# New tables of turns for four streams, and pairs of RWKV scans joined into one scan of 256 steps

## The chip, the cores and the metric

The program runs on one core of one Trainium2 chip. Its time is the device time of one execution in microseconds (us). Before the change three executions took 2016.50, 2019.72 and 2025.91 us, median 2019.72.

## The reference

Sixteen sequences of 128 tokens with 256 channels go through four layers in a row: an RWKV block, a perceiver layer (cross attention over 256 keys and an MLP), a decoder layer (self attention, cross attention and an MLP), and a second RWKV block with other weights. All of it is fp32. The heart of an RWKV block is a recurrence over the tokens, for 32 heads of 8 by 8 numbers:

```
def step(s, rkvw):
    r_t, k_t, v_t, w_t = rkvw
    a = k_t[..., :, None] * v_t[..., None, :]
    out = jnp.einsum('bhi,bhij->bhj', r_t, u * a + s)
    s = a + w_t[..., :, None] * s
    return (s, out)
```

with `w = exp(-exp(time_decay + tanh(xw @ td_w1) @ td_w2))`. Around it stand a layer norm, five mixings of each token with the one before it, four projections, a norm over each head of 8, a gate, an output projection and a second part with two projections, a squared relu and a sigmoid gate.

## The kernel before

Channels lie on the 128 partitions in two halves (`NC_` = 2, index c), tokens along the free axis. One sequence is a group (`GB` = 1). Four streams, 0 to 3, each have buffers of their own and work on a group each; a loop is one layer, with four rounds of four groups, so there are four loops (RWKV0, PERCEIVER, DECODER, RWKV1) of four rounds. Round 0 of a loop is written out, rounds 1 to 3 are the body of a hardware loop.

Each engine runs the same programs of steps: an RWKV group has 24 steps, a perceiver group 16, a decoder group 29. A step issues what its engine has to do for it, and then yields. `in_turns` takes the steps of the four streams in the order of a string of digits, `TURNS`, one string for each loop: a digit is one step of that stream. `BEHIND` says how many steps of a group are left for the next round, so streams 2 and 3 finish a group while streams 0 and 1 have begun the next. The two RWKV loops share one string, `MIXING`. All five engines follow the same string, each engine is a queue in order, and semaphores join them. A digit that follows soon on the same digit leaves little work of other streams between two steps that depend on each other. `BankRing` walks the same order and deals out the eight banks of PSUM in a ring (a tile of four banks is aligned to four), so the order also decides which earlier tile has to be read before a new one may be filled.

The names that matter, in an RWKV group. Step 7 to 9: the projections `k`, `td1`; `v`, `td2`; `r`, `g`. ScalarE copies k, v, r out, makes `e1` by Exp, and `ws`, the decays, by Exp (L1129). GpSimd makes `vlo` (L1642) and `ruk` = r * k (L1648). Step 10: TensorE's `bonus` (waits for `ruk`) and the first two tiles `vb.c.j`, which copy the rows of v to all partitions; steps 11 to 13 the other six tiles. For each of these eight tiles (c = 0, 1; j = 0 to 3) VectorE multiplies k by v into two of the eight 128-token rows of `kv[c]` (L1349), and scans the two rows (L1360, with `ws` as the factor). `ws` is 0 at token 0, so a scan starts there from what the row holds, the state. After j = 3 GpSimd multiplies `kv[0]` by r (L1652), VectorE `kv[1]` (L1366). Step 14: `y`, TensorE sums `kv[0]` and then `kv[1]` over rows, each half waiting for its product. Step 15: `gmean` (needs L1372 of VectorE), step 16: `gvar` (needs a Square), after it ScalarE's Sqrt; step 17: `gscale`; step 18: `wo`.

In the decoder the scores `ds` are masked (L1523, L1525 VectorE, L1684, L1687 GpSimd), their maximum is taken (L1514) and subtracted (L1516), and TensorE transposes them (`dt`, L1023) for ScalarE's Exp. In the perceiver `ps` are scores, L1464 takes their maximum, and `pt` are the scores again, transposed, in four banks.

All matmuls but the transposes stand in the trace under L702, and all activations under L1062.

## Time and profile before

| | |
|---|---|
| three executions, us | 2016.50, 2019.72, 2025.91 |
| the profiled execution, us | 2025.3 |
| its span, us | 2023.5 |
| mean granted clock of TensorE | 0.898 |
| busy: TensorE / VectorE / ScalarE / GpSimd, us | 1731.3 / 1155.7 / 827.3 / 503.7 |

The span runs from the first to the last instruction, and 1.8 us of the profiled execution lie outside it. TensorE is busy for 86% of it. A busy time counts how long instructions of an engine were under way; an engine can be free of work and still be waited for. What counts is which wait ends last at a place, so the rows below give waits of single places as well as sums.

### The profile page before, as it was taken

To read this page: it belongs to the slowest core of one execution; us is meant where nothing else is said; L and a number is where in the kernel's file an instruction comes from. 1 tells how busy PE (TensorE), PEld (TensorE's weight loads), DVE (VectorE), ACT (ScalarE), POOL (GpSimd) and SP (SyncE) were. 2 spreads that over 40 slices of the span, in tenths; PEclk is the share of its full clock that TensorE was granted. 3 is DMA by queue.
4 is the path that set the end of the run, shared out by engine and by line. 5 is a ranking of instruction groups with operands and counts; after the bars stand their busy time and mean duration, and the time that the engine had idled before them with its cause. 6 is when DMAs were issued, how large, how long until landed. Compare 5 with 4: busy or idle time off the path is not lost.

```text
span 2023.5 us, 44849 instructions
## 1 busy us (share of the span) xinstructions
PE 1731.3 (86%) x16416; PEld 1518.8 (75%) x16416; DVE 1155.7 (57%) x2470; ACT 827.3 (41%) x2043; POOL 503.7 (25%) x484
## 2 busy tenths in 40 slices
PE   5889798987799898997889889898887798898988
PEld 4777686876688787886878778787776587776867
DVE  2857659385344444444675857747634638567394
ACT  2243241422245444455556555455522243232423
POOL 1424143241000000001342423514312214142240
PEclk9798797988899999999999999989986788797988
DMA  4000000001110101000200000000000000000000
GB/s 153 1 20 4 7 17 7 18 1 32 72 53 7 34 7 33 5 23 14 79 1 25 15 15 25 1 15 18 7 6 3 7 15 4 13 12 7 18 1 11
DMA packets 33336, 40.78 MB, mean 20 GB/s; under 512 B 7776, under 2 KB 32480, under 8 KB 32608
## 3 DMA queue, kind: packets, MB, share of 16 engines
q1 hardware_dynamic: 33120, 37.76, 5.7%
q8 instruction: 152, 2.49, 0.5%
q14 instruction: 64, 0.52, 0.1%
HBM read 29.36 MB, written 8.39 MB: 19 GB/s over the span
## 4 chain that ended last, share of the span: by engine, by line
PE 52%; issue 21%; DVE 18%; POOL 3%; ACT 3%; DMA 1%; DVEq 1%; SPq 0%; POOLq 0%; ACTq 0%
PE ps L702 48%; DVE arena L1360 4%; DVE arena L1349 3%; ACT arena L1062 2%; PE ps L1023 2%; DVE mx L1514 2%; DVE arena L1328 1%; POOL rs L1623 1%; POOL arena L1652 1%; DVE arena L1525 1%; PE ps L887 1%; DVE arena L1516 1%; DVE arena L1319 1%; DVE arena L1523 1%; DVE arena L1464 1%
## 5 line engine op out<-in xcount | busy, mean ns | idle before, releaser
L702 PE MATMUL ps<-arena,wa 128*128 128x128 f32 (+4 forms) x3968 | 540.0, 298 | 31.2 <-POOL arena L1648 13.8
L702 PEld LDWEIGHTS ps<-arena,wa 128*128 128x128 f32 (+4 forms) x3968 | 493.3, 203 | 64.1 <-issue 29.7
L702 PE MATMUL ps<-arena,wb 128*128 128x128 f32 (+3 forms) x3584 | 503.8, 302 | 26.1 <-POOL arena L1648 10.4
L702 PEld LDWEIGHTS ps<-arena,wb 128*128 128x128 f32 (+3 forms) x3584 | 456.3, 206 | 57.8 <-issue 24.6
L1062 ACT ACTIVATE arena<-ps 128x256 f32<-128x256 f32 (+5 forms) x480 | 261.8, 558 | 492.8 <-PE ps L702 373.8
L1623 POOL TENSOR_TENSOR rs<-sd,cst 128x1 f32<-128x1 f32 x128 | 84.0, 656 | 937.1 <-ACT sd L1062 936.4
L1360 DVE TENSOR_TENSOR_SCAN arena<-arena 128x128 f32<-128x128 f32 x512 | 229.4, 489 | 8.8
L702 PE MATMUL ps<-arena 128*32 128x128 f32 (+2 forms) x3584 | 146.4, 301 | 20.7 <-issue 11.4
L1633 POOL TENSOR_TENSOR arena<-arena 128x256 f32<-128x256 f32 x160 | 119.2, 763 | 123.6 <-DVE arena L1328 122.9
L702 PEld LDWEIGHTS ps<-arena 128*32 128x32 f32 (+1 forms) x3584 | 110.3, 144 | 45.9 <-issue 29.6
L1062 ACT ACTIVATE sq<-xc 128x256 f32<-128x256 f32 x128 | 53.3, 416 | 222.2 <-DVE xc L1290 188.2
L702 PEld LDWEIGHTS ps<-cst,sq 128*128 128x128 f32 x640 | 97.9, 220 | 60.2 <-issue 23.2
L702 PE MATMUL ps<-cst,sq 128*128 128x1 f32 (+1 forms) x640 | 102.5, 271 | 32.4 <-issue 9.9
L702 PE MATMUL ps<-arena,cst 128*32 128x256 f32 (+1 forms) x640 | 78.8, 460 | 56.1 <-DVE arena L1366 37.6
L1062 ACT ACT_TABLE_LOAD x90 | 115.5, 1283 | 5.0 <-issue 3.4
L1652 POOL TENSOR_TENSOR arena<-arena 128x1024 f32<-128x1024 f32 x32 | 75.5, 2358 | 152.4 <-DVE arena L1360 152.4
L1349 DVE TENSOR_TENSOR arena<-arena,ps 128x254 f32<-128x254 f32 x256 | 101.9, 398 | 15.5 <-PE ps L702 12.8
L1062 ACT ACTIVATE sd<-ps,cst 128x1 f32<-128x1 f32 (+1 forms) x160 | 42.3, 266 | 165.4 <-PE ps L702 164.7
L1023 PE MATMUL ps<-cst,arena 128*128 128x128 f32 x512 | 72.6, 288 | 39.6 <-DVE arena L1516 28.1
L702 PEld LDWEIGHTS ps<-arena,cst 128*32 128x32 f32 (+1 forms) x640 | 35.9, 149 | 81.9 <-DVE arena L1366 51.1
L1062 ACT ACTIVATE arena<-ps,wb 128x128 f32<-128x128 f32 x224 | 69.5, 369 | 64.2 <-DVE arena L1455 47.4
L1023 PEld LDWEIGHTS ps<-cst,arena 128*128 128x128 f32 x512 | 59.1, 147 | 48.5 <-issue 37.0
(106 smaller groups left out, 2244.8 us busy)
## 6 DMA issues: line engine op xcount, KB each, us to landing
between<-X SPq DMA_DIRECT2D x48, 128.0 KB, 1.7
xin<-between SPq DMA_DIRECT2D x48, 128.0 KB, 2.1
wa<-in_dec SPq DMA_DIRECT2D x1, 4369.0 KB, 14.3
cin<-in_ctx SPq DMA_DIRECT2D x32, 128.0 KB, 2.2
wb<-in_perc SPq DMA_DIRECT2D x1, 3723.0 KB, 18.7
wa<-in_rwkv SPq DMA_DIRECT2D x1, 2672.0 KB, 9.4
wb<-in_rwkv SPq DMA_DIRECT2D x1, 2672.0 KB, 9.5
xin<-in_x SPq DMA_DIRECT2D x16, 128.0 KB, 2.0
```

Of the source, the lines that this page charges most:

```text
L702: return pe.matmul(o, lhsT, rhs, start=start, stop=stop, skip_group_check=True)
L887: m = pe.transpose(o[:, t], ca[:, t], const("ident"))
L1023: m = pe.transpose(o[:, n // 4, (n % 4) * T:(n % 4 + 1) * T], q.tt[:, NH // 2 * u + n, :], const("ident"))
L1062: return nc.scalar.activation(o, i, fn, **kw)
L1319: V.tensor_tensor(q.sx, q.xap[:, :, 0:T], xa, ALU.subtract).then_inc(q.shifted.sem, 1)
L1328: m = V.scalar_tensor_tensor(by_row(q.tmp[n % 2][:, c]), by_row(pair(h, q, f"maa.{n}")[:, c]), vec(w, R, "maa", 2 * n + c), sxc(c), ALU.ad ...
L1349: V.tensor_tensor(q.kv[c][:, j::4].rearrange("p j (b t) -> p j b t", b=GB)[:, :, :, 1:T], by_row(q.kk[h.loop][:, c])[:, :, 0:T - 1].rearra ...
L1360: m = V.tensor_tensor_scan(q.kv[c][:, s], q.ws[:, c].rearrange("p b t -> p (b t)"), q.kv[c][:, s], 0.0, ALU.mult, ALU.add)
L1514: V.tensor_reduce(half(q.mx, u), half(q.tt, u), AX.X, ALU.max).then_inc(q.max_ready.sem, 1)
L1623: G.tensor_tensor(q.rs[:, 0:1], q.sd[:, 0:1], const("mhalf", w=1), ALU.pow).then_inc(q.inverted.sem, 1)
L1633: G.tensor_tensor(rows(q.xf[n]), rows(q.tmp[n % 2]), q.xap[:, :, 1:T + 1], ALU.add).then_inc(q.xf_ready.sem, 1)
L1652: G.tensor_tensor(q.kv[0], q.kv[0], wide(q.rr[:, 0], S8), ALU.mult).then_inc(q.r_state[0].sem, 1)
```

## The change

The three strings of turns are new (the RWKV loops again share one). The number of steps and of digits is the same. In the decoder's string no digit followed directly on itself before; six do now, and digits that recur with one other between them went from 8 to 16. In the RWKV string these counts go from 4 to 6 and from 13 to 9, in the perceiver's from 3 to 2 and from 10 to 11.

The rows of `kv` are laid out anew: rows 2j and 2j + 1 now hold what rows j and j + 4 held, so the two rows of a tile lie side by side. One scan of 256 steps takes the place of two of 128; its factors are `ws` written twice in a row (with 0 at both places of token 0, where the second row starts over). The buffer `ws` is twice as long, its Exp writes 2 x 2 x 127 elements in place of 2 x 127 and its Memset four in place of two. The other edits follow the layout: `y` reads two neighbouring rows, and the state is placed in the new order.

```
-MIXING = ("312032102103210323103201023121303201032321020231130310213332012013210210301312203120321032103120")
+MIXING = ("310210321032021300021320321320230311032011320120123312013021233103231201323101201203201323132310")
...
-    ("321203103210321032103210323012103201321021032310321032102130321031203210210323102031203123103231"
-     "02103210321032103210"),
+         ("231230130210210132012332300132132031020103213013020123012132130102310232103322102031023132010132"
+          "30233110212102303120"),
...
-                q.ws = cut(NC_, GB, T)
+                q.ws = cut(NC_, 2, T)
...
-                        m = mm(o[RH * j:RH * (j + 1)], const("down", c, RH), q.kv[c][:, j::4, :], start=(c == 0),
+                        m = mm(o[RH * j:RH * (j + 1)], const("down", c, RH), q.kv[c][:, 2 * j:2 * j + 2, :], start=(c == 0),
...
-                f(q.ws[:, :, :, 1:T].rearrange("p c b t -> p (c b) t"), q.e1[:, :, 0:T - 1], ACT.Exp,
+                f(q.ws[:, :, :, 1:T],
+                  q.e1[:, :, 0:T - 1].rearrange("p (c o) t -> p c o t", o=1).to_broadcast([P, NC_, 2, T - 1]), ACT.Exp,
                   scale=-1.0).then_inc(q.decay.sem, 1)
...
-                            q.kv[c][:, j::4].rearrange("p j (b t) -> p j b t", b=GB)[:, :, :, 1:T],
+                            q.kv[c][:, 2 * j:2 * j + 2].rearrange("p j (b t) -> p j b t", b=GB)[:, :, :, 1:T],
...
-                        for s in (j, j + 4):
-                            m = V.tensor_tensor_scan(q.kv[c][:, s], q.ws[:, c].rearrange("p b t -> p (b t)"),
-                                                     q.kv[c][:, s], 0.0, ALU.mult, ALU.add)
+                        both = q.kv[c][:, 2 * j:2 * j + 2].rearrange("p j t -> p (j t)")
+                        m = V.tensor_tensor_scan(both, q.ws[:, c].rearrange("p g t -> p (g t)"), both, 0.0, ALU.mult,
+                                                 ALU.add)
```

Two places of the new order. The first is VectorE's queue in the body of RWKV0's loop, from the last multiplication of stream 1's `gscale` (L1384, in the changed kernel L1385) to the product of stream 2's second half (L1366, now L1367); `arena_2` is stream 2's buffer, and a SCALAR_TENSOR_TENSOR of L1360 is a scan. Before:

```order
L1384 TENSOR_TENSOR arena_1<-arena_1,ps 128x256
L1386 REGISTER_ALU
L1348 REGISTER_ALU
L1349 TENSOR_TENSOR arena_2<-arena_2,ps 128x2x127
L1356 REGISTER_ALU
L1360 SCALAR_TENSOR_TENSOR arena_2<-arena_2 128x128 x2
...
L1366 TENSOR_TENSOR arena_2<-arena_2 128x1024
```

Now, the whole of it:

```order
L1385 TENSOR_TENSOR arena_1<-arena_1,ps 128x256
L1387 REGISTER_ALU
L1349 REGISTER_ALU
L1350 TENSOR_TENSOR arena_2<-arena_2,ps 128x2x127
L1357 REGISTER_ALU
L1361 SCALAR_TENSOR_TENSOR arena_2<-arena_2 128x256
L1349 REGISTER_ALU
L1350 TENSOR_TENSOR arena_2<-arena_2,ps 128x2x127
L1357 REGISTER_ALU
L1361 SCALAR_TENSOR_TENSOR arena_2<-arena_2 128x256
L1367 TENSOR_TENSOR arena_2<-arena_2 128x1024
```

Before, the four rows from L1348 to L1360 stood there four times (all of c = 1); now twice, and the other two multiplications and scans of stream 2 stand further ahead, before stream 3's and before `X_0`.

The second place is ScalarE's queue in the same loop body, around the Sqrt for stream 0's `gvar` (`sd_0`, 128x32); `arena_3<-ps,wa` are the two Exp that make stream 3's `e1`, and the row with `arena_3` alone makes its `ws`. Before:

```order
L1062 ACTIVATE arena_3<-ps 128x256
L1142 REGISTER_ALU
L1062 ACT_TABLE_LOAD
L1062 ACTIVATE sd_0<-ps,cst 128x32
L1139 REGISTER_ALU
L1062 ACTIVATE sq_1<-arena_1 128x256
```

Now:

```order
L1062 ACTIVATE arena_3<-ps 64x128
L1143 REGISTER_ALU
L1062 ACT_TABLE_LOAD
L1062 ACTIVATE sd_0<-ps,cst 128x32
L1121 REGISTER_ALU
L1062 ACTIVATE vhi_3<-ps 128x256
L1062 ACTIVATE arena_3<-ps 128x256
L1124 REGISTER_ALU
L1062 ACT_TABLE_LOAD
L1062 ACTIVATE arena_3<-ps,wa 128x128 x2
L1129 REGISTER_ALU
L1062 ACTIVATE arena_3<-arena_3 128x4x127
```

Stream 0's Sqrt now stands ahead of stream 3's Exp, so a table is loaded before it and another behind it. The body of an RWKV loop has 6 table loads in place of 4; over the whole execution it is 106 in place of 90.

## Rows read from the trace of the kernel before

**Rows 1.** The page: busy time, share and instructions; then tenths in 40 slices.

```profile
PE 1731.3 (86%) x16416; PEld 1518.8 (75%) x16416; DVE 1155.7 (57%) x2470; ACT 827.3 (41%) x2043; POOL 503.7 (25%) x484
...
DVE  2857659385344444444675857747634638567394
...
PEclk9798797988899999999999999989986788797988
```

**Rows 2.** Stretches, one round of RWKV0, perceiver, decoder each: busy us, granted clock.

```profile
core 0: us, PE busy (x) PEld busy (x) DVE busy (x) ACT busy (x) POOL busy (x), PEclk, DMA share, GB/s
...
131.00:253.00 122.00, 105.58 (x811) 89.75 (x810) 77.42 (x196) 40.77 (x120) 37.17 (x44) 0.85 0.04 11
...
711.00:820.00 109.00, 99.15 (x1216) 89.29 (x1215) 42.17 (x80) 51.15 (x101) 2.20 (x4) 0.97 0.07 19
...
1199.00:1336.00 137.00, 119.81 (x1277) 110.56 (x1277) 86.71 (x128) 73.24 (x171) 48.96 (x28) 0.93 0.05 15
```

**Rows 3.** Waits of TensorE over the span: us in total, times, longest us.

```profile
PE ps L702 <- DVE arena L1366: 37.6, 14, 4.6
PE ps L1023 <- DVE arena L1516: 28.1, 21, 3.2
PE ps L702 <- POOL arena L1648: 24.2, 11, 3.4
PE ps L702 <- issue: 23.6, 14, 3.7
```

**Rows 4.** Waits of TensorE in round 1 of RWKV0, 131 to 253 us.

```profile
PE ps L702 <- DVE arena L1366: 5.7, 2, 4.6
PE ps L702 <- POOL arena L1648: 3.3, 1, 3.3
PE ps L702 <- DVE arena L1372: 2.5, 2, 1.6
PE ps L702 <- issue: 2.4, 1, 2.4
```

**Rows 5.** Timeline before stream 2's `y`: start us, us, engine, line, [idle before].

```profile
216.09 0.71 PE L702 MATMUL ps<-X,cst 128*128 128x128 f32 x4
...
217.28 2.36 POOL L1652 TENSOR_TENSOR arena<-arena 128x1024 f32<-128x1024 f32 x1 [4.70 <-DVE arena L1360]
...
217.57 2.05 PE L702 MATMUL ps<-arena,wa 128*128 128x128 f32 x16 [0.34 <-DVE arena L1384]
...
218.22 2.02 DVE L1360 TENSOR_TENSOR_SCAN arena<-arena 128x128 f32<-128x128 f32 x2
...
220.16 0.39 DVE L1349 TENSOR_TENSOR arena<-arena,ps 128x254 f32<-128x254 f32 x1
220.58 0.74 DVE L1360 TENSOR_TENSOR_SCAN arena<-arena 128x128 f32<-128x128 f32 x2
221.24 0.39 DVE L1349 TENSOR_TENSOR arena<-arena,ps 128x254 f32<-128x254 f32 x1
...
223.52 1.23 DVE L1366 TENSOR_TENSOR arena<-arena 128x1024 f32<-128x1024 f32 x1
224.66 0.41 DVE L1290 TENSOR_TENSOR xc<-X,ps 128x256 f32<-128x256 f32 x1
...
224.80 1.08 PE L702 MATMUL ps<-arena,cst 128*32 128x256 f32 x8 [4.61 <-DVE arena L1366]
```

**Rows 6.** Timeline before stream 1's `bonus` in the same round.

```profile
176.55 2.35 POOL L1652 TENSOR_TENSOR arena<-arena 128x1024 f32<-128x1024 f32 x1 [1.76 <-DVE arena L1360]
...
176.88 2.29 DVE L1319 TENSOR_TENSOR arena<-arena 128x256 f32<-128x256 f32 x1
...
181.19 0.68 PE L702 MATMUL ps<-arena,wa 128*128 128x128 f32 x4 [3.26 <-POOL arena L1648]
```

**Rows 7.** The scan's line: duration ns min/median/max; then its group on the page.

```profile
L1360 DVE TENSOR_TENSOR_SCAN arena<-arena x512: 391/424/2359, 56.9 to 1983.5; 128x128 f32<-128x128 f32 x171
...
L1360 DVE TENSOR_TENSOR_SCAN arena<-arena 128x128 f32<-128x128 f32 x512 | 229.4, 489 | 8.8
```

**Rows 8.** ScalarE: the Exp of `ws`, and a table load before a Sqrt.

```profile
175.40 0.41 ACT L1062 ACTIVATE arena<-arena 128x254 f32<-128x254 f32 x1
...
243.48 1.28 ACT L1062 ACT_TABLE_LOAD   x1
246.25 0.29 ACT L1062 ACTIVATE sd<-ps,cst 128x32 f32<-128x32 f32 x1 [1.48 <-PE ps L702]
```

**Rows 9.** Waits of TensorE in round 2 of the decoder, 1198 to 1336 us.

```profile
PE ps L1023 <- DVE arena L1516: 6.4, 5, 2.0
PE ps L702 <- ACT arena L1062: 3.1, 7, 0.7
```

**Rows 10.** Wait of TensorE in round 1 of the perceiver, 600 to 711 us.

```profile
PE ps L702 <- issue: 5.2, 2, 3.7
```

More of the change, by code:

```diff
@@ L41 @@
 MASKED = -1e30
-MIXING = ("312032102103210323103201023121303201032321020231130310213332012013210210301312203120321032103120")
+MIXING = ("310210321032021300321020321320230311032011320120123312013021233103231201323101201201203320132310")
 TURNS = (MIXING,
-    ("3210132023123002103213113020312032103021302320321010321131032021"),
-    ("321203103210321032103210323012103201321021032310321032102130321031203210210323102031203123103231"
-     "02103210321032103210"),
-    MIXING)
+         ("3210321303231200102313201210213032132013022132313010130201203201"),
+         ("231230130210210132012332300132132031020103213013020123012132130102310232103322102031023132010132"
+          "30233110212102303120"),
+         MIXING)
 BEHIND = ((0, 2, 6, 8), (0, 2, 8, 10), (0, 2, 8, 10), (0, 2, 6, 8))
@@ L1100, in rwkv @@
                     a = 2 * NC_ * GB + c * GB * S8
-                    f(q.kv[c].rearrange("p j (b t) -> p j b t", b=GB)[:, :, :, 0],
-                      q.st[:, a:a + GB * S8].rearrange("p (j b) -> p j b", b=GB), ACT.Copy).then_inc(
+                    f(q.kv[c].rearrange("p (j g) t -> p g j t", g=2)[:, :, :, 0],
+                      q.st[:, a:a + S8].rearrange("p (g j) -> p g j", g=2), ACT.Copy).then_inc(
                         q.s0_placed.sem, 1)
```

## The prediction

> **What bounds the kernel now.** I read the page's busy shares first, then the waits of TensorE, then the rounds one by one, and last the timeline at the places where TensorE stood. TensorE is busy for 86% of the span [rows 1], so it is the bound, and all the others matter only where they make it wait. Its idle time is 2023.5 - 1731.3 = 292 us, of which about 20 are the start. The rest is many short waits in a fixed pattern. By stage [rows 2]: in a round of RWKV0 TensorE is busy 105.6 of 122 us, in a round of the perceiver 99.2 of 109, of the decoder 119.8 of 137; that leaves 16, 10 and 17 us a round. With eight RWKV rounds (the two loops run the same order) and four of each other kind, the RWKV rounds hold the most. There VectorE is busy 77 of 122 us, and the page's slices show it in bursts of 8 and 9 tenths [rows 1]. Also there the granted clock is 0.85 against 0.93 to 0.97 in the other two [rows 2]: TensorE's matmuls themselves go slower in the stage in which it waits most.
>
> TensorE's longest waits of the whole span are on L1366 (37.6 us), VectorE's product in front of the second half of `y`; then L1516 (28.1) in the decoder, L1648 (24.2), the `ruk` in front of `bonus`, and 23.6 us that no instruction explains [rows 3]. In one RWKV round the reader is to see four entries that make 13.9 of the 16 us [rows 4]: 5.7 on L1366 (4.6 for stream 2, so 1.1 for stream 1), 3.3 on L1648 (stream 1), 2.5 on L1372 (two `gmean`), 2.4 called issue (stream 3's `gvar`, behind a Sqrt's wait in the same queue).
>
> **The scans.** A VectorE operation on two SBUF inputs takes 0.41 us for 256 elements and 1.23 for 1024 [rows 5], so 1.07 ns an element on a fixed 0.14 us. A scan of 128 takes 0.424 [rows 7]: less 0.14, 0.284 for 128 elements, 2.2 ns each. A scan of 256 should then take 0.14 + 0.57 = 0.71 us, where the pair took 0.74 from first start to last end [rows 5]. That is 0.03 us for each of 256 pairs, 8 us of VectorE. If the scan's own fixed part is larger, more: at most 0.74 - 0.42 = 0.32 a pair, 82 us, at least nothing. I take 0.04, 10 us.
>
> The Trainium skill ("DVE: opcode table, instruction layouts, handler registers and perf-mode slots", section Datapath and trigger behaviour) says that the built-in scan runs at half throughput, since each element waits for the one before it. The row's 2.2 ns against 1.07 for the other operations agrees; at full throughput a scan of 256 would be expected near 0.41 and the change would save some 80 us of VectorE.
>
> There is a second part: the pairs' mean, 0.489 an instruction, lies above the median of 0.424 [rows 7]; over 512 it is 33 us of waiting inside the scans. The timeline shows how: GpSimd's L1652 runs from 217.28 to 219.64, and the two scans that start at 218.22 take 2.02 us in place of 0.74; in the same way L1319 took 2.29 us beside another L1652, from 176.88 [rows 5, 6]. One scan in place of two can be caught once in place of twice. That is worth between 0 and 33 us of VectorE; I take 8. All of this is VectorE's time; of it only what lies in front of a wait of TensorE counts, about four scans before each of the two waits on L1366 in a round, 4 x 0.04 x 2 = 0.3 us. It is inside the RWKV sum below.
>
> The skill's page "SBUF — State Buffer", section SBUF: two separate sides, has a rule that speaks against the joined scan: VectorE with two SBUF inputs and GpSimd share a port pair that one instruction holds to its end. L1319's 2.29 us beside L1652's 2.35 agrees [rows 6]. By it a GpSimd instruction that comes up behind a scan waits for up to 0.7 us where it waited for up to 0.42; with `vlo` and `ruk` both caught that is 0.6 us more in front of a `bonus`, 8 x 0.6 = 5 us in all.
>
> **The RWKV turns (taken: -4 a round).** Stream 2's `y`: before, VectorE had four multiplications and four pairs of scans (each 0.42 + 0.66 = 1.08 us from start to start, 220.16 to 221.24) and the product (1.2) behind L1384, 5.5 us in all, while TensorE had little to do: `vb` (0.4), stream 0's mean (0.7), `vb`, stream 1's `wo` (2.05) and `y`'s first half (0.6). It waited 4.6 us, 1.3 of them by L1652 holding the scans, so 3.3 by the order alone [rows 5]. Now two of the four groups stand there, and two are further ahead: 2.1 us less. I put this wait at 1.0 us, from 3.3 to 4.6: -3. Stream 1's `y` waited 1.1; in the new order two TensorE steps more lie in front of it and VectorE's queue is nearly empty there: -1.1. Stream 1's `bonus` waited 3.3 because GpSimd's queue held L1652 of stream 0 ahead of four operations for `ruk`, the last behind L1319's held 2.29 us [rows 6]; now L1652 of stream 0 comes before stream 1's `k`, with three steps of other streams more in between: -3.3. Against this stream 0's `bonus` has 1.8 us of other work in front of it (5.2 before) and needs some 2.7: +1. Sum -6.4. The string is as irregular as the old one (six doubled digits for four), and intervals before `gmean` and `gvar` of streams 1 to 3 are shorter (1.0 to 1.8 us of other work before `gvar`, from 1.6 to 3.4): I give back 2.4, so -4. Bounds: all four entries gone, -14; all four kept and the new ones added, +4. For eight rounds -32.
>
> **The decays and the table loads (taken: +4).** The Exp of `ws` writes twice the elements: 0.41 us now [rows 8], so between nothing and 0.41 more, 32 times, 0 to 13 us of ScalarE. It is hidden by ScalarE's being busy 41 of 122 us, and VectorE needs `ws` only behind three other steps. Without cover it lies ahead of the copy of r and so of `ruk`. I take nothing. The two more table loads a round at 1.28 us [rows 8] are 16 x 1.28 = 20.5 us of ScalarE. The load before the Sqrt runs while ScalarE waits for `gvar` anyway, as in rows 8, where it ended 1.48 us before its Sqrt could begin. The one behind it stands in front of stream 3's Exp, its copy of r and its `ruk`. I take 0.5 us a round, +4; bounds 0 and +20.5.
>
> **The decoder (taken: +8).** Here VectorE's softmax sets the waits, 6.4 us a round on L1516 and 3.1 on ScalarE [rows 9]. The new string gives stream 0 and 3 more work in front of `dt` for cross attention (8 us from 6), but takes it from `ds` of three streams (1.0, 0.9 and 1.8 us from 1.7, 2.1 and 3.0), and has six doubled steps, where nothing covers the way over another engine and back. +2 a round, bounds -4 and +6, times four.
>
> **The perceiver (taken: -4).** Its largest wait is 5.2 us at `pt` of stream 3, called issue [rows 10]; no instruction of another engine ends near it, and it stands where three short-matmul steps follow each other. In the new order `down` of another stream (3.7 us of large matmuls) stands between them. It may go, and may come back where `pc` of streams 0 and 1 now touch. -1 a round, bounds -5 and +5, times four.
>
> **The sum.** -32 + 4 + 8 - 4 = -24 us on the profiled execution's 2025.3, so 2001. That execution lies 5.6 us above the median of 2019.7; the same -24 on the median is 1996.
>
> **Rivals.** (1) The decoder and the perceiver lose what RWKV gains. Its place is the doubled and nearly doubled digits: 16 recurrences at a distance of two where there were 8. For it: in the decoder VectorE is busy 87 of 137 us [rows 2] and each softmax comes in pieces of 1.2 us, so a short interval seldom finds it free. Against it: the waits on L1516 are few and short. It decides when the decoder gains more than 5 us of wait a round: +6 x 4, the perceiver +4 x 4, table loads fully in view +12, RWKV only -2.5 x 8: +32, 2052; with half of these, near 2035. (2) The waits only move: the four entries shrink, but `gmean`, `gvar` and `bonus` of other streams take their place; RWKV -1.5 x 8, the loads +4, the decoder +4: -4, 2016. For it: the old string too had most of its intervals covered and still left 14 us. (3) The clock helps: with 4 to 6 us less of waiting in a round the granted clock of RWKV goes from 0.85 towards the 0.95 of the perceiver, and TensorE's 105 us of work shrink by some 3 to 5: -60, 1960. Against it: the decoder's 0.93 to 0.97 comes with as much idle time a round as RWKV has. (4) The joined scan costs more than its pair, if long scans go slower: an element at 2.2 ns gives no reason for it; I count it under the slower side.
>
> **How the numbers follow.** My forecast 0.45, its own range 1978 to 2010. Rival 3: 0.16. Rival 2: 0.18. Rival 1, with 4: 0.21. A measurement of this kernel can tell about 0.5%, 10 us, from no change. Faster by over 0.5% (below 2009.6): the forecast nearly whole, rival 3 and a little of rival 2: 0.61. Within: 0.19. Slower (above 2029.8): most of rival 1: 0.20. The range reaches to rival 3 below and to the middle of rival 1 above: 1962 to 2034.
>
> **What would show it.** In the changed profile: the scan's line at 256 instructions with a median near 0.70 us, VectorE's busy total down by 15 to 20; TensorE's waits on L1367 (L1366 before) under 20 us in place of 37.6, on L1649 (`ruk`) under 15; 106 table loads; RWKV rounds of 116 to 118 us in place of 120 to 122, at a granted clock of 0.86 to 0.88; decoder rounds of 138 to 140. I am wrong if RWKV rounds keep their length, or if the decoder's grow by over 4 us, or if the perceiver's change by more than 4.

## The result, and the profile after

Four executions of the changed kernel took 1904.6 to 1913.5 us, median 1907.9; four of the kernel before on the same chip 2010.7 to 2025.9, median 2018.1. The ratio is 0.9445, 95% interval 0.9404 to 0.9485. The forecast was 1996, its range ended at 1962: the direction was right, the size a fifth of what came. The profiled execution took 1910.1, its span is 1908.3, at a granted clock of 0.936 against 0.898.

The page of the changed kernel, with the lines that answer to [rows 1, 7] (busy, share and instructions; then tenths in 40 slices; then groups with busy time and mean ns):

```profile
PE 1662.8 (87%) x16416; PEld 1465.2 (77%) x16416; DVE 1107.3 (58%) x2214; ACT 851.6 (45%) x2059; POOL 517.9 (27%) x484
...
DVE  2957666584534243444765755755754656758385
...
PEclk9899898989999999998999989989999789898999
...
L1361 DVE TENSOR_TENSOR_SCAN arena<-arena 128x256 f32<-128x256 f32 x256 | 192.1, 750 | 8.8
...
L1062 ACT ACT_TABLE_LOAD x106 | 136.0, 1283 | 8.6 <-issue 3.6
```

The reader is to see that the same 16,416 matmuls took 1731.3 us before and take 1662.8 now. Of the 115.2 us by which the span is shorter, 68.5 are TensorE's own busy time and 46.7 its idle time (292.2 to 245.5). Busy time multiplied by the mean clock is 1555 before and 1556 now, and between 1549 and 1566 in each experiment below that has these 16,416 matmuls. TensorE's work has not changed; it goes faster.

TensorE's waits over the span, against [rows 3]:

```profile
PE ps L702 <- ACT sq L1062: 22.7, 37, 2.2
PE ps L702 <- DVE rs L1381: 21.8, 9, 3.4
PE ps L702 <- issue: 21.5, 15, 2.9
PE ps L723 <- POOL rs L1624: 20.8, 11, 4.2
...
PE ps L1023 <- DVE arena L1517: 14.7, 8, 3.6
PE ps L702 <- POOL arena L1649: 12.4, 12, 1.4
```

The wait on the product ahead of `y` (37.6 before) is gone from the list, that on `ruk` halved. In their place stand waits for the Squares in ScalarE's queue (22.7 us, 9.9 before), `gscale`, which waits for a Reciprocal in VectorE's queue (L1381), and in the decoder the norms' `scale` behind GpSimd's queue (L1624).

One round of RWKV0, perceiver and decoder, against [rows 2] (length, busy us of TensorE, its weight loads, VectorE, ScalarE, GpSimd, then the clock):

```profile
225.00:333.00 108.00, 96.24 (x807) 83.70 (x806) 71.99 (x164) 44.04 (x123) 39.37 (x44) 0.92 0.04 12
540.00:647.00 107.00, 100.43 (x1213) 89.49 (x1212) 42.39 (x80) 50.92 (x100) 2.19 (x4) 0.97 0.06 19
1112.00:1254.00 142.00, 119.37 (x1252) 108.06 (x1244) 85.54 (x128) 73.60 (x170) 48.05 (x28) 0.94 0.05 15
```

RWKV's round lost 9 us of TensorE's busy time and some 5 of its idle time, at a clock of 0.92 for 0.85. The decoder's window has about the same work (1,252 matmuls for 1,277) and 5 us more of waiting. TensorE's waits in this decoder round, against [rows 9]:

```profile
PE ps L723 <- POOL rs L1624: 4.2, 1, 4.2
PE ps L1023 <- DVE arena L1517: 3.8, 2, 3.6
PE ps L702 <- ACT arena L1062: 2.4, 6, 0.5
PE ps L1023 <- issue: 2.2, 1, 2.2
```

The five short waits on L1516 became two, one of them of 3.6 us, and one of 4.2 came up at stream 1's norm. In the perceiver's round the 5.2 us called issue [rows 10] are 2.9.

By loop, from the first matmul of each loop's first group to that of the next loop's (us; one execution of each kernel):

| | RWKV0 | perceiver | decoder | RWKV1 |
|---|---|---|---|---|
| before | 471.7 | 432.8 | 547.4 | 551.7 |
| after | 422.8 | 414.6 | 565.6 | 485.3 |
| difference | -48.9 | -18.2 | +18.2 | -66.4 |

The six later RWKV rounds give 73.0 of this (119 to 122 us before, 107 to 109 now; RWKV1's last, which runs into the kernel's end, went from 138.5 to 126.8). The two rounds 0, where one layer's last steps run beside the next layer's first, give 42.3: RWKV1's went from 171.3 to 141.4, RWKV0's from 111.3 to 98.9. The perceiver's gave 11.8 of its 18.2; the decoder's grew by 5.3.

The same four loops as stretches (columns as above), before:

```profile
19.90:491.60 471.70, 407.69 (x3103) 342.98 (x3103) 309.46 (x781) 157.17 (x465) 148.30 (x174) 0.86 0.04 13
491.60:924.40 432.80, 387.21 (x4688) 347.91 (x4688) 173.29 (x331) 195.56 (x387) 8.79 (x16) 0.97 0.09 29
924.40:1471.80 547.40, 468.08 (x5161) 428.94 (x5161) 351.78 (x537) 296.33 (x679) 196.30 (x112) 0.96 0.06 19
1471.80:2023.50 551.70, 468.31 (x3466) 398.91 (x3466) 316.22 (x803) 176.53 (x511) 150.11 (x178) 0.82 0.03 9
```

and after:

```profile
20.00:442.80 422.80, 376.20 (x3103) 323.26 (x3103) 285.10 (x653) 169.69 (x473) 156.26 (x174) 0.92 0.05 14
442.80:857.40 414.60, 387.60 (x4753) 346.47 (x4753) 173.75 (x331) 195.00 (x388) 8.81 (x16) 0.98 0.09 31
857.40:1423.00 565.60, 479.68 (x5096) 434.27 (x5093) 348.85 (x535) 296.18 (x679) 196.60 (x112) 0.94 0.06 18
1423.00:1908.30 485.30, 419.30 (x3470) 361.14 (x3470) 294.67 (x677) 188.99 (x519) 156.03 (x178) 0.91 0.03 10
```

Length less TensorE's busy time is its idle time. So each loop's difference splits into idle time and TensorE's own time (us):

| | RWKV0 | perceiver | decoder | RWKV1 |
|---|---|---|---|---|
| idle, before | 64.0 | 45.6 | 79.3 | 83.4 |
| idle, after | 46.6 | 27.0 | 85.9 | 66.0 |
| difference in idle time | -17.4 | -18.6 | +6.6 | -17.4 |
| difference in busy time | -31.5 | +0.4 | +11.6 | -49.0 |

In the five steady RWKV rounds (RWKV0's 1 to 3, RWKV1's 1 and 2) the mean length fell from 120.5 to 108.2 us. 3.6 of these 12.3 are idle time (15.7 to 12.1); the other 8.7 are the same matmuls at a higher clock: 17 us of a round are at half clock (1.2 of 2.4 GHz) in place of 35.

### The profile page after: what moved, and what is told of

Its sections match the earlier page's. It is cut to its first block, busy times and chain, and to the rows that moved or that the text cites. A ratio compares the mean times of both kernels' runs of the same rounds, so it can differ in the third digit from the quotient of the medians.

```text
span 1908.3 us, 44551 instructions
## 1 busy us (share of the span) xinstructions
PE 1662.8 (87%) x16416; PEld 1465.2 (77%) x16416; DVE 1107.3 (58%) x2214; ACT 851.6 (45%) x2059; POOL 517.9 (27%) x484
## 4 chain that ended last, share of the span: by engine, by line
PE 64%; DVE 13%; issue 12%; ACT 5%; POOL 4%; DMA 1%; DVEq 1%; SPq 0%; POOLq 0%; ACTq 0%
PE ps L702 60%; ACT arena L1062 3%; PE ps L1023 3%; DVE arena L1350 2%; POOL arena L1634 2%; DVE arena L1361 1%; POOL arena L1688 1%; DVE arena L1517 1%; DVE mx L1515 1%; DVE arena L1465 1%; ACT sq L1062 1%; DVE arena L1329 1%; PE ps L887 1%; DVE X L1427 1%; PE ps L723 1%
## 5 line engine op out<-in xcount | busy, mean ns | idle before, releaser
L702 PE MATMUL ps<-arena,wa 128*128 128x128 f32 (+3 forms) x3968 | 521.7, 292 | 22.1 <-ACT arena L1062 9.3
L702 PEld LDWEIGHTS ps<-arena,wa 128*128 128x128 f32 (+3 forms) x3968 | 476.6, 198 | 51.1 <-issue 15.1
L702 PE MATMUL ps<-arena,wb 128*128 128x128 f32 (+3 forms) x3584 | 473.2, 291 | 20.9 <-POOL arena L1649 6.2
L702 PEld LDWEIGHTS ps<-arena,wb 128*128 128x128 f32 (+3 forms) x3584 | 427.4, 197 | 51.2 <-issue 22.9
L1624 POOL TENSOR_TENSOR rs<-sd,cst 128x1 f32<-128x1 f32 x128 | 83.8, 655 | 1004.8 <-ACT sd L1062 1004.8
L1361 DVE TENSOR_TENSOR_SCAN arena<-arena 128x256 f32<-128x256 f32 x256 | 192.1, 750 | 8.8
L702 PE MATMUL ps<-arena 128*32 128x128 f32 (+2 forms) x3584 | 144.9, 300 | 17.2 <-issue 6.2
L1634 POOL TENSOR_TENSOR arena<-arena 128x256 f32<-128x256 f32 x160 | 131.1, 838 | 37.3 <-DVE arena L1329 34.4
L702 PEld LDWEIGHTS ps<-cst,sq 128*128 128x128 f32 x640 | 88.6, 200 | 52.2 <-issue 31.6
L1653 POOL TENSOR_TENSOR arena<-arena 128x1024 f32<-128x1024 f32 x32 | 75.6, 2364 | 127.0 <-DVE arena L1361 127.0
L1297 DVE TENSOR_TENSOR arena<-xc,ps 128x256 f32<-128x256 f32 x112 | 46.7, 417 | 100.1 <-PE ps L723 100.0
L1062 ACT ACTIVATE arena<-arena,wa 128x128 f32<-128x128 f32 x160 | 70.1, 486 | 58.6 <-DVE arena L1297 58.5
L1517 DVE TENSOR_TENSOR arena<-arena,mx 128x1024 f32<-128x1024 f32 x64 | 90.0, 1407 | 2.2
```

Source lines behind the costliest of these rows:

```text
L702: return pe.matmul(o, lhsT, rhs, start=start, stop=stop, skip_group_check=True)
L1062: return nc.scalar.activation(o, i, fn, **kw)
L1297: V.tensor_tensor(dst, q.xc[:, :, :], wide(tile_of(h, q, f"scale{i}")[:, 0:N], NC_), ALU.mult).then_inc(q.dve_took.sem, 1)
L1361: m = V.tensor_tensor_scan(both, q.ws[:, c].rearrange("p g t -> p (g t)"), both, 0.0, ALU.mult, ALU.add)
L1517: V.tensor_tensor(half(q.tt, u), half(q.tt, u), inner(half(q.mx, u), T), ALU.subtract).then_inc(q.s_sub.sem, 1)
L1624: G.tensor_tensor(q.rs[:, 0:1], q.sd[:, 0:1], const("mhalf", w=1), ALU.pow).then_inc(q.inverted.sem, 1)
```

## Where a round of RWKV stands

Round 2 of RWKV0 before the change, cut at 293 us, where VectorE's burst begins (busy us of each engine and instructions, then the granted clock):

```profile
253.00:293.00 40.00, 39.26 (x344) 35.21 (x343) 17.97 (x52) 17.82 (x61) 13.74 (x20) 1.00 0.07 22
293.00:353.00 60.00, 46.90 (x348) 36.78 (x346) 56.33 (x134) 12.34 (x35) 21.85 (x21) 0.80 0.02 6
```

A third of the round is TensorE's: 98% busy at full clock. Half of it is VectorE's: 94% busy, and in it TensorE both waits and runs at a clock of 0.80. The prediction's one window of 122 us [rows 2] showed the mean of the two, 77 of 122, and hid this. The experiments ask three things: what VectorE's time is worth there, what TensorE's waits are worth, and which part of the new order counts.

## Experiments

Times are medians; each ratio is to the kernel before, run in turn on the same chip.

**1. The parts alone.** e1: the joined scans with the old strings. e2: the new strings with the old scans. e3: the changed kernel with the decoder's old string. e4: with the old strings of decoder and perceiver.

```
e1: TURNS = before's three strings       e2: q.ws, q.kv, scans = before's
e3: TURNS[DECODER] = before's            e4: TURNS[PERCEIVER], TURNS[DECODER] = before's
```

> The joined scans and the doubled decays alone, with the three old strings of turns. Theory A (the order did it): the scans are worth their 10 to 18 us of VectorE at most, part of it on the path: 2018 goes to 2005 to 2015, RWKV rounds stay at 118 to 122 us and their granted clock at 0.85 to 0.87. Theory B (the scans did it, because VectorE's bursts set TensorE's waits): 2018 goes to below 1960, RWKV rounds near 112 us.

> The three new strings alone, with the old scans in pairs. Theory A: nearly the changed kernel's time, 1912 to 1925, RWKV rounds of 109 to 111 us at a clock of 0.92 to 0.93. Theory B: 1950 or more.

> The changed kernel with the decoder's old string. The decoder's stretch grew by 18 us in the change (547 to 566). If its string did that by itself, this kernel takes 1888 to 1895, with 547 us for the decoder. If the decoder's stretch is longer because its neighbours overlap with it otherwise, the time stays at 1900 to 1915.

> The changed kernel with the old strings of both the perceiver and the decoder, so the RWKV string and the scans alone are new. If the perceiver's string is worth the 18 us by which its stretch shrank, this takes 18 us more than the kernel with only the decoder's old string, 1905 to 1912. If the 18 us came from the overlap with the RWKV loops, both take the same.

| | us | ratio, interval | RWKV0 / perceiver / decoder / RWKV1 |
|---|---|---|---|
| e1 | 2005.0 | 0.9914, 0.9884 to 0.9944 | 459.1 / 433.0 / 554.2 / 541.5 |
| e2 | 1932.9 | 0.9561, 0.9509 to 0.9612 | 435.3 / 415.0 / 566.0 / 491.3 |
| e3 | 1907.7 | 0.9441, 0.9388 to 0.9494 | 419.4 / 415.1 / 552.3 / 492.6 |
| e4 | 1936.8 | 0.9585, 0.9527 to 0.9644 | 423.9 / 435.0 / 563.1 / 492.5 |

The scans are worth 18 us alone (interval 11 to 23) and some 23 on top of the new strings (the changed kernel against e2, by the ratios); the strings make the rest. e2 lies above the 1912 to 1925 of its theory A, and e1's steady rounds took 115 to 118 us. The decoder's new string is worth nothing: e3 is as fast as the changed kernel. The perceiver's is worth 29 us next to the new RWKV string (e4 against e3; 18 were expected), 20 of them in the perceiver's loop and all of these in its round 0 (114.3 to 93.8). With the old RWKV string, the two together gave nothing (e13 below against e1). The strings act on each other where one loop runs into the next.

**2. VectorE's time, taken away.** Of the two scans of each pair only one runs in e10 (in the kernel before), and in e11 the joined scan does 128 of its 256 steps (in the changed kernel).

```
e10: -for s in (j, j + 4):        e11: -tensor_tensor_scan(both, ws[:, c] ..., both, ...)
     +for s in (j,):                   +tensor_tensor_scan(both[:, 0:T], ws[:, c, 0], both[:, 0:T], ...)
```

> The kernel before with only the first of each two scans; the second row of each pair stays an unscanned product, so y is another. VectorE loses 0.33 us x 32 = 10.6 us a round, nearly all of it in the stretch where it is saturated. Theory C: rounds shorter by 8 to 11 us, the whole by 65 to 85, 1935 to 1960. Theory D (TensorE's bound with single waits): at most the waits on L1366, 5 us a round, 1980 or more.

> The changed kernel with scans over the first 128 steps alone; the second row stays an unscanned product, so y is another. VectorE loses 0.27 us x 32 = 8.6 us a round. Theory C: in the new order VectorE's work is spread, so less of this comes back: 2 to 5 us a round, 1870 to 1892. If VectorE still sets the pace there as before: 1840 to 1860.

e10: 1935.6, ratio 0.9568 (0.9511 to 0.9625). VectorE's busy time fell by 100.0 us (1155.7 to 1055.7), the span by 87.6. e11: 1854.9, ratio 0.9173 (0.9131 to 0.9214). VectorE fell by 71.0, the span by 59.6. That is in the range for a VectorE that still sets the pace (1840 to 1860) and not in theory C's 1870 to 1892: its time is worth about as much in the new order as in the old. In both some 85% of the VectorE time taken away comes back as time of the kernel, though VectorE is busy for only 57% of the span. The two stretches of above in e10, cut at the same matmuls (the round begins 20 us earlier there):

```profile
233.30:273.30 40.00, 39.26 (x344) 35.20 (x343) 18.03 (x53) 17.82 (x61) 13.79 (x20) 1.00 0.08 22
273.30:321.80 48.50, 41.17 (x348) 32.24 (x347) 43.17 (x103) 12.67 (x35) 21.76 (x21) 0.91 0.03 7
```

The first stretch is as long as before. In the second VectorE has 43 us to do for 56, the same 348 matmuls are through in 48.5 us for 60, and the clock is 0.91 for 0.80. That last is a second gain, which comes along by itself: TensorE's busy time fell by 39.3 us over the span.

**3. TensorE's waits, filled or moved.** `busy` issues n matmuls of a constant into a tile that is about to be written. e5 and e8 put some ahead of the waits of the kernel before; in both they also change the sum in `y`, since they start a sum in other columns of its bank while its own is pending. e12 puts 26 a round where TensorE doesn't wait. e7 moves one digit, so that two of stream 2's scan groups come ahead of stream 3's.

```
+def busy(o, n):
+    for _ in range(n):
+        mm(o, const("mean"), const("ident"))
e5:  busy: bonus s1 8, y s1 3, y s2 9, gvar s3 6       e8: busy: y s2 9
e12: busy: mix s0 9, mix s1 9, fr s2 8
e7:  -...0103013122031...   +...0103012312031...
```

> The kernel before, with matmuls of constants whose result nothing reads, issued ahead of four waits of TensorE in each RWKV group round: 8 ahead of stream 1's wait for bonus, 3 and 9 ahead of the second half of y of streams 1 and 2, 6 ahead of stream 3's gvar. They add 26 matmuls of about 0.27 us a round and take no wait away. Clock theory (a wait of some us is followed by a stretch at half clock, and that costs as much again as the wait): the waits end when they ended, RWKV rounds fall from 120 to 112 to 116 us, the granted clock there rises from 0.85 to over 0.92, the whole from 2020 to 1965 to 1990. Waits-only theory (what the new order gave back was the waits themselves): no gain, 2015 to 2040.

> The kernel before with the 9 constant matmuls ahead of the second half of stream 2's y alone. Clock theory: the half-clock stretch behind this wait (17 us in round 1 of RWKV0, from 223 to 240 us) shortens or goes; the round falls by 3 to 5 us, the whole to 1985 to 2000. Waits-only theory: 2018 to 2030.

> The kernel before with 26 constant matmuls a round more, whose result is overwritten, in the stretch in which TensorE is busy for 97% of the time: 9 each in front of mix of streams 0 and 1, 8 in stream 2's fr. The same number in the stretch in which VectorE is saturated cost 0.2% with an interval that holds nothing. Theory C: here they cost their full time, 26 x 0.24 = 6 us a round, the whole 2065 to 2075. If TensorE's work counted alike everywhere, or nowhere, this would cost what the others did: 2020 to 2035.

> The kernel before with one digit of the RWKV string moved: stream 2's first step of its second half stands ahead of stream 3's vb step in place of two behind it, so that two of the four groups of multiplication and scans come earlier on VectorE, as in the new string. The prediction's reckoning: stream 2's wait before y's second half falls from 3.0 to 4.6 us to about 1 to 2.5, -2.1 a round; with the clock as much again: 2020 goes to 1985 to 2003. Rival: the groups of stream 3 that now stand behind move the wait to stream 3's gvar and y, and the time stays within 5 us.

| | us | ratio, interval |
|---|---|---|
| e5 | 2030.8 | 1.0023, 0.9999 to 1.0046 |
| e8 | 2020.7 | 0.9993, 0.9963 to 1.0023 |
| e12 | 2061.5 | 1.0180, 1.0139 to 1.0221 |
| e7 | 2021.8 | 0.9985, 0.9959 to 1.0012 |

26 more matmul operations a round cost 36 us where TensorE sets the pace (e12), and 5 in VectorE's stretch, an amount that can't be told from nothing (e5). They lifted the mean clock from 0.898 to 0.915 and won no time by it: TensorE's busy time grew by 30.9 us, and that took up what waits and clock gave. So e5 shows that waits can be filled there for nothing, not what the round would take without half clock. In e8 the wait of 4.6 us became 2.4, and that at stream 2's `gmean` went from 0.9 to 1.8. In e7 the wait ahead of stream 2's `y` fell from 4.6 to 1.2 us, and the round kept its length: 1.9 us stand at stream 1's `wo` (0.3 before) and 1.8 at stream 2's `gmean` (0.9 before). The wait moved: the waits on L1366 fell from 37.6 to 19.7 us over the span, but TensorE's idle time in the two RWKV loops only from 147.4 to 143.3. Shortening one wait is worth next to nothing in this stretch.

**4. An order of my own.** If VectorE's queue sets the length, any string that lets fewer multiplications and scans pile up in it should do. e9 is the kernel before with 14 digits of the RWKV string moved by that rule.

```
-312032102103210323103201023121303201032321020231130310213332012013210210301312203120321032103120
+312032102103210323103201023121303201032320120231013312133032121032010210301012210320133203123120
```

> The kernel before with another RWKV string, made from the old one by moving 14 digits by one to five places, by a single rule: walking down a round in the order, add VectorE's work of each step and take off TensorE's (durations of the trace), never below zero, and make the mean of this stock of VectorE work small, while no interval between two steps of a stream gets shorter than its shortest way over the other engines any more than in the old string. The mean falls from 3.18 us to 1.78 (the new string has 2.04, the string with one digit moved 3.20). Theory C (VectorE sets the pace for half of each RWKV round, from 293 to 353 us, where it is busy for 56.3 of 60 us; the string is worth what it takes from that stock): RWKV rounds fall from 120 to 108 to 113 us, the whole from 2022 to 1940 to 1970. Theory D (the new string gained through the single waits of TensorE or by something else that it happens to have): 2005 to 2040.

2014.6, ratio 0.9974 (0.9950 to 0.9998), which is theory D's range. The rule fails: steady rounds of 119 to 120 us, and the busy stretch only became longer and less dense (in round 2 of RWKV0 VectorE is busy for 60.8 of 70 us, where it was for 56.3 of 60). That VectorE's time counts (e10, e11) doesn't yet say which order saves any.

**5. Where in the string the gain lies.** The old and the new string give each stream the same number of steps up to digit 16, up to 69 and up to 96, so TensorE and VectorE have the same steps to do in each part of the two. By these marks a steady round has (TensorE's us between the marks; of it idle; of it at half clock; round 1 of RWKV0):

| steps | before | strings only (e2) | after |
|---|---|---|---|
| 1 to 16 | 14.9, 0.2, 0.0 | 15.1, 0.3, 0.0 | 15.1, 0.3, 0.0 |
| 17 to 55 | 45.9, 4.8, 3.7 | 47.4, 4.6, 6.8 | 45.1, 3.8, 3.4 |
| 56 to 69 | 18.7, 1.1, 6.5 | 14.6, 0.0, 0.0 | 14.6, 0.0, 0.0 |
| 70 to 96 | 40.6, 10.4, 23.9 | 34.3, 9.4, 13.7 | 32.3, 7.5, 13.7 |

Nearly all of this round's gain lies behind step 55, where most of the scans are; in the mean of the five steady rounds, by the same marks, it is 11.5 of 12.6 us. Four kernels splice the strings there, all with joined scans and the other two strings new: e13 has the old RWKV string, e14 the new order up to 55, e16 up to 69, e15 only from 70.

```
e14: new[:54] + "3" + old[55:]     e16: new[:69] + old[69:]     e15: old[:69] + new[69:]
```

> The changed kernel with the old string for the two RWKV loops; 54.9 us of its steady round of 117.5 should stand in its last 41 of 96 steps (in the kernel before 58.1, in the changed one 46.8). Both theories below: rounds of 117 to 118 us, all in all 1970 to 1980 us, which is the base for the three hybrids. The strings give every stream the same number of steps up to step 16, step 69 and step 96, and after one changed digit up to step 55, so they can be spliced there.

> The changed kernel, RWKV steps 1 to 55 in the new order, 56 to 96 in the old. Theory M (the new string brings work of VectorE ahead of the stretch in which VectorE paces the round; in the tables-only kernel VectorE does 2 us more in steps 17 to 55 and 4 us less after them): steps 56 to 96 take 3 to 5 us less than with the old string, rounds of 113 to 114, about 1945 us. Theory P (the order inside the last 27 steps decides, where VectorE's work stands in front of TensorE's steps): rounds of 117, within 10 us of the kernel with the old RWKV string.

> The changed kernel, RWKV steps 1 to 69 in the old order, 70 to 96 in the new. Theory P: the last 27 steps take 33 us in place of 39, rounds of 111 to 112, about 1925 us. Theory M: VectorE's work is not moved ahead, the stretch is as long as VectorE's work in it, rounds of 116 to 117, about 1968.

> The changed kernel, RWKV steps 1 to 69 in the new order, 70 to 96 in the old. Theory M: most of the gain, rounds of 110 to 111, about 1920 us. Theory P: steps 56 to 69 in 14.6 us in place of 16.3, the last 27 steps still 38 to 39, rounds of 115 to 116, about 1958. If neither half alone gives anything and only both together do, the two theories are both incomplete.

| | us | ratio, interval | 56 to 69 | 70 to 96 |
|---|---|---|---|---|
| e13 | 2006.2 | 0.9908, 0.9876 to 0.9939 | 17.2 | 38.6 |
| e14 | 1973.1 | 0.9775, 0.9710 to 0.9840 | 17.0 | 38.3 |
| e16 | 1960.6 | 0.9673, 0.9617 to 0.9730 | 14.6 | 38.0 |
| e15 | 1959.3 | 0.9681, 0.9629 to 0.9733 | 17.2 | 32.1 |
| after | 1907.9 | 0.9445, 0.9404 to 0.9485 | 14.6 | 32.5 |

(The last columns are of round 2.) The gains add: the new order of the first 69 steps brings 46 us and that of the last 27 brings 47, together 93 of the 98 between e13 and after. Inside a round the parts behind step 55 take nearly their own time whatever stands ahead of them, and the last part has the larger share (6.6 us of 10.5 in the mean of the five steady rounds).

The times themselves fit neither theory throughout. The base of both was wrong: e13 was put at 1970 to 1980 and came at 2006. Against e13 as it came, e15's -47 us is theory P's -50 and not M's -7, but e14's -33 and e16's -46 are nearer to M's -30 and -55 than to P's -10 and -17. Yet M's mechanism, that the steps behind 55 get shorter because VectorE's work is done ahead of them, isn't what e14 shows. In steps 56 to 69 of round 2 VectorE has 2.4 us less to do than in e13 (11.8 for 14.2), and they take as long. In the mean of the five steady rounds steps 56 to 96 take 54.4 us for 55.1, and the gain stands in steps 1 to 55, 60.3 for 63.0, with the same idle time (3.9) and 5.5 us of half clock for 11.2. Of e14's 33 us 11 lie in RWKV1's round 0 (159.6 to 148.7).

The last 27 steps of round 2 of RWKV0 in e13, cut where stream 2's `y` starts (columns as above):

```profile
319.90:334.20 14.30, 12.14 (x89) 9.86 (x88) 12.43 (x25) 1.09 (x4) 5.69 (x3) 0.76 0.05 12
334.20:358.60 24.40, 16.65 (x112) 12.48 (x111) 14.91 (x30) 7.79 (x17) 2.67 (x5) 0.72 0.03 7
```

The same in e15:

```profile
306.40:322.40 16.00, 12.11 (x85) 10.38 (x84) 14.58 (x31) 1.20 (x4) 5.79 (x3) 0.68 0.04 10
322.40:338.50 16.10, 11.34 (x115) 8.96 (x114) 11.80 (x24) 7.79 (x17) 2.55 (x4) 0.99 0.05 11
```

TensorE's busy time in these 27 steps fell from 28.8 to 23.5 us, so 5.3 of the 6.6 between the two lie in the matmuls themselves. One of them in e13 and in e15 (start us, us, engine, line, operation, [idle before]), the second half of stream 2's `y`:

```profile
339.26 1.08 PE L702 MATMUL ps<-arena,cst 128*32 128x256 f32 x8 [4.42 <-DVE arena L1367]
```

```profile
324.16 0.64 PE L702 MATMUL ps<-arena,cst 128*32 128x256 f32 x8 [1.09 <-DVE arena L1367]
```

VectorE's queue ahead of that `y`, in e13, has three groups between the product (L1367) and the last scan that GpSimd's L1653 held:

```profile
331.94 2.36 POOL L1653 TENSOR_TENSOR arena<-arena 128x1024 f32<-128x1024 f32 x1 [4.31 <-DVE arena L1361]
332.87 1.97 DVE L1361 TENSOR_TENSOR_SCAN arena<-arena 128x256 f32<-128x256 f32 x1
...
334.76 0.39 DVE L1350 TENSOR_TENSOR arena<-arena,ps 128x254 f32<-128x254 f32 x1
335.18 0.69 DVE L1361 TENSOR_TENSOR_SCAN arena<-arena 128x256 f32<-128x256 f32 x1
...
337.98 1.23 DVE L1367 TENSOR_TENSOR arena<-arena 128x1024 f32<-128x1024 f32 x1
```

In e15 `wo` (TensorE, 1.95 us) runs beside the last two, and the product follows 0.46 us behind the start of `y`:

```profile
320.55 1.95 PE L702 MATMUL ps<-arena,wa 128*128 128x128 f32 x16
320.81 1.00 DVE L1361 TENSOR_TENSOR_SCAN arena<-arena 128x256 f32<-128x256 f32 x1
321.73 0.39 DVE L1350 TENSOR_TENSOR arena<-arena,ps 128x254 f32<-128x254 f32 x1
322.15 0.69 DVE L1361 TENSOR_TENSOR_SCAN arena<-arena 128x256 f32<-128x256 f32 x1
...
322.88 1.23 DVE L1367 TENSOR_TENSOR arena<-arena 128x1024 f32<-128x1024 f32 x1
```

The same eight matmuls of `y` take 1.08 us behind a wait of 4.4, and 0.64 behind one of 1.1. In e13 half clock begins 1.2 us before that wait ends and lasts for 13.7. And now VectorE waits for TensorE; its longest wait in this window of e13, and the same wait in e15:

```profile
DVE arena L1377 <- PE ps L702: 5.7, 1, 5.7
```

```profile
DVE arena L1377 <- PE ps L702: 0.6, 1, 0.6
```

So the loss seems to feed itself: TensorE waits for VectorE, then works at half clock, and VectorE, which paces the stretch, runs dry. That is read from these rows; no run kept the order and changed the clock alone.

**6. What in the last 27 steps does it.** In the old order stream 0's `fk` (3.65 us of TensorE) stands behind all of VectorE's scans. e18 gives the kernel before the new order from stream 2's `y` on; e19 adds e7's digit.

```
e18: -...20321032103120   +...20120320132310        e19: e18, and ...0103012312031... as in e7
```

> The kernel before, with only the last 14 digits of its RWKV string in the order of the new one: stream 0's fk (3.65 us of TensorE alone) stands ahead of stream 3's y, beside VectorE's scans for it, and no longer behind it, where VectorE did 0.4 us of work in those 3.65. Stream 2's y keeps its wait of 4.6. Theory O (what counts is how much of TensorE's long steps lies beside VectorE's work in the last 27 steps): these take 34 to 36 us in place of 38 to 40, rounds of 117, 1985 to 1995 us. Theory W (TensorE's waits count, and the half clock behind them): the wait at y stays, so under 10 us, 2012 or more.

> The kernel of e18 with e7's moved digit as well, which alone took 3 us off the wait of stream 2's y and nothing off the round. Theory O: the digit now counts, since nothing behind it makes the round wait for VectorE's queue again: 2 to 3 us a round less than e18, 1965 to 1975 us. Theory W: the digit is worth as little as alone; the same as e18.

e18: 2013.7, ratio 0.9945 (0.9926 to 0.9964). e19: 2014.8, ratio 0.9954 (0.9920 to 0.9988). Theory O is out. Theory W's times came (2012 or more, and e19 the same as e18), with gains of 11 and 10 us; RWKV1's round 0 alone is 12 and 7 us shorter in the two traces, and the steady rounds take 117 to 122. `fk` now lies beside 2.7 us of VectorE's work (0.4 before), but the six steps from stream 0's `var1` on and a part of `fk` are at half clock, and `fk` takes 5.1 us in place of 3.7. The overlap is given back by the clock. What is left as the difference to e15, beside the joined scans and the strings of perceiver and decoder, are the steps ahead of stream 2's `y`: `wo` of stream 0 behind two `vb` steps and not ahead of them, and both of stream 3's last `vb` steps behind that `y`. That this is what keeps the clock up wasn't tried.

**7. A faster version.** e6 is the changed kernel with `busy` ahead of the four largest waits that it still has.

```
+busy: gscale s1 8, gvar s3 4 (RWKV); scale1 s1 10, dt s2 8 (decoder, cross attention's norm and transposes)
```

> The changed kernel with such matmuls ahead of its own largest waits: in the RWKV rounds 8 ahead of stream 1's gscale and 4 ahead of stream 3's gvar, in the decoder 10 ahead of stream 1's scale1 and 8 ahead of stream 2's first transposes of cross attention. Clock theory: 1908 goes to 1880 to 1895, with a granted clock of 0.95 or more. Waits-only theory: 1905 to 1925.

1894.9, ratio 0.9348 (0.9311 to 0.9385), clock 0.954: some 20 us less than the changed kernel by the two ratios, whose intervals don't meet (13 by the medians). RWKV's loops didn't gain (423.6 and 489.7); the decoder's went from 565.6 to 551.2, the perceiver's from 414.6 to 409.3. The seven builds with the decoder's new string and without `busy` took 566 to 575 us there, so 551 lies outside their spread. Where TensorE and not VectorE sets the pace, filling waits did pay.

## Why the prediction was wrong

**What held.** The terms of the forecast are waits of TensorE, and as waits they nearly came. RWKV's turns and table loads were put at -32 + 4, and TensorE's idle time in the two RWKV loops fell by 34.8 us; the decoder at +8, and it grew by 6.6. Only the perceiver's -4 was far off: -18.6, 9.6 of them in its round 0. In a steady RWKV round it fell by 3.6, where -4 was said. Before the 2.4 given back the sum was -6.4; its four waits moved by -3.8 for stream 2's `y` (-3 said), -1.5 for stream 1's `y` (-1.1), -1.9 for stream 1's `bonus` (-3.3) and +0.7 for stream 0's (+1): -6.5, partly by luck, since the misses cancel.

Also the scan's median is 692 ns (0.71 us reckoned). The scans' group fell by 24.7 us in e1 and 37.3 in the changed kernel (18 reckoned), VectorE's busy total by 48.4 (15 to 20 said). There are 106 table loads; whether they have a part in the new wait on L1381 wasn't tried. The waits on L1367 and on `ruk` fell to under the 20 and 15 stated.

**The step that failed is that the forecast left TensorE's clock at nothing.** A steady RWKV round came 12.3 us shorter, and 8.7 of them are TensorE's busy time, 104.8 to 96.1 us for the same matmuls. Over the span it is 68.5 of the 115.2 us, all of it in the two RWKV loops (-80.5; the decoder's +11.6 stands against it). The clock was in rival 3 (0.16), which came nearest, and even there too small: TensorE's work was to shrink by 3 to 5 us a round, but by the rows' own 105.6 us at 0.85 a clock of 0.95 makes it 94.5, 11 less. The evidence was in the rows: eight matmuls of `y` took 1.08 us behind the wait of 4.61 [rows 5], where the first half of the same `y` was put at 0.6. The argument against it, that the decoder has as much idle time at 0.93 to 0.97, counted idle time a round, and not where it lies.

Three things more were wrong or weak in the forecast.

(a) *A wait isn't a price.* e7 took 3.4 us off the wait of stream 2's `y`, about what was worked out for it, and it came back at other places. A sum of single waits can be right for one change of order, as here, and wrong for the next.

(b) *It counted VectorE's time at 0.3 us a round.* "Of it only what lies in front of a wait of TensorE counts" is wrong: e1 turned 24.7 us of VectorE into 18 us of time, e10 100.0 into 87.6. The 10 + 8 us worked out for the scans should have stood in the sum nearly whole, some 13 us more. By e1's trace most of that, too, is TensorE's own time (-11.8 us, idle time -4.2). The page's slices of 8 and 9 tenths, read for the prediction, showed VectorE's bursts; the sum didn't use them.

(c) *Rounds 0 were taken as rounds like the others.* RWKV's two gave 42 us, where two steady rounds gave 24, and the perceiver's gave 12, where each of its others gave 3 at most.

**The perceiver** was put at -4 and brought -18 in its loop, 12 of them in its round 0; the rest is -3 in two rounds and nothing in the last, inside the bounds given. **The decoder** was put at +8 (bounds -16 and +24) and its loop grew by 18, 11.6 of them TensorE's own time at a lower clock (0.94 for 0.96). With its old string in place (e3) that loop was 13 us shorter and RWKV1's 7 longer, and the kernel as fast. Over all builds the loop takes 547 to 563 us with the old string (twelve builds) and 566 to 575 with the new (seven). So the loop's sign was right, and the kernel's time doesn't show it.

**The rule on the shared port pair** (the Trainium skill, "SBUF — State Buffer", section SBUF: two separate sides), from which a longer `bonus` followed by 5 us in all, had no such effect here: the wait on `ruk` fell from 24.2 to 12.4. That fall is mostly the order's; but in e1, which has the long scans in the old order, it was 22.3, and so no longer either. The holding itself is there with the joined scans too: in e13 a scan of 256 steps that starts 0.9 us behind a GpSimd product of 2.36 us takes 1.97 in place of 0.69.

**Open:** which step's place keeps the clock up (e18 and e19 don't show it), and so why this order is faster than e9's or e18's. The same decoder string takes 547, 554, 563 and 552 us in the kernel before, e1, e4 and e3. Most of that is the clock again: the loop is at half clock for 47, 57, 75 and 55 us, with 79, 81, 84 and 80 us idle. Part of it may be chance, since each is one execution, and ten executions of the kernel before, run beside e13, took 2016 to 2037 us at granted clocks between 0.889 and 0.904. In e4 a wait called issue at stream 3's transposes is also up to 5.6 us long, where it is 2.0 in the kernel before and in e1; the profile names nothing that ended it.

## What to carry to other kernels

Read the bound stretch by stretch, a fraction of a round at a time: an engine that is busy for 57% of the span can still set its length, and where it does, its own work is a price, and a single wait of TensorE can move without being worth anything. Multiply TensorE's busy time by its granted clock for each version; if the product stands still while busy time moves, the clock is part of the change and needs a term of its own. Compare two orders between marks where the same steps have been done, and splice them there before asking why; count first rounds and transitions as rounds of their own.

## What the runs showed of the hardware

- Half clock and not idle time is most of what this order saved. In the mean of the five steady RWKV rounds the kernel before has 35.5 of 120.5 us at half clock with 15.7 idle, the changed one 17.1 of 108.2 with 12.1. The amount of idle time alone doesn't set it: e5 has 12.7 idle, nearly as little, and 25.9 at half clock.
- The clock also falls behind short waits. In round 1 of RWKV0 of the changed kernel TensorE waited 0.42, 0.48 and 0.78 us between small groups of matmuls. Inside the last of these waits it went to half clock, for 13.7 us:

```profile
190.48 0.71 PE L702 MATMUL ps<-arena,cst 128*128 128x128 f32 x4 [0.42 <-DVE arena L1373]
...
192.81 0.38 PE L702 MATMUL ps<-vhi,up_r 32*128 32x256 f32 x1 [0.48 <-DVE arena L1385]
...
194.08 1.04 PE L702 MATMUL ps<-cst,sq 128*128 128x32 f32 x4 [0.78 <-ACT sq L1062]
...
193.40:207.10 13.70, 10.68 (x56) 9.62 (x60) 11.77 (x24) 2.61 (x5) 4.90 (x3) 0.50 0.04 11
```

- A scan of 256 steps takes 0.692 us, one of 128 0.424: 2.1 ns a step on 0.16 fixed.
- In e8 nine matmuls start sums of their own in other columns of the bank in which `y`'s sum is pending, and that is its only edit; the output came out different, as in e5. Where no sum was pending (e6, e12) such matmuls left the output as it was. So it seems that they spoil the pending sum.
